# Selective scan and path choice on eight cores: a last group of one tile with the mixing folded into its weights, and x of two chunks made under one table load

## Chip, cores and metric

One Trainium2 chip, all 8 cores. Each core computes one of the 8 sequences and nothing passes between cores. The metric is the device time of the slowest core in microseconds, as the median of several runs.

## What is computed

Each core has a sequence of 1024 tokens by 128 channels. A state-space block comes first, then a block that chooses one of 9 small two-layer networks for each token, each with its residual and layer norms:

```python
h = (hidden - mu) * rsqrt(var + EPS) * norm_w + norm_b
x, z = split(h @ in_proj_w.T)                  # 256 channels each
x = silu(causal_conv(x, conv_w, 4 taps) + conv_b)
dt, Bm, Cm = split(x @ x_proj_w.T, [64, 80])
dt = softplus(dt @ dt_proj_w.T + dt_proj_b)
hstate = exp(dt * A) * hstate + (dt * x) * Bm  # 256 channels x 16 states, token by token
y = sum(hstate * Cm) + x * D
x = _layernorm(x0 + (y * silu(z) @ out_proj_w.T + x0))
x_mixed = mix[0] * x[t-1] + mix[1] * x[t] + mix[2] * x[t+1]
scores = tanh(x_mixed @ Wo1 + bo1) @ Wo2 + bo2
idx = argmax(scores)                           # one of 9 paths
collapsed = (x_mixed @ W1[idx] + b1[idx]) @ W2[idx] + b2[idx]
out = _layernorm(x + (_layernorm(x + collapsed) * gamma + beta))
```

All is float32, but for the one-hot choice, which is bfloat16.

## The kernel before

The 1024 tokens are cut into five chunks, `CH = [152, 248, 248, 248, 128]`. I count them as first to fifth; in the code and in names like x(2) they are c = 0 to 4. A chunk has 8 units of work (`W`): 2 blocks of 128 channels by 4 groups of states (`NG`). For each unit ScalarE writes the decays exp(dt A) to PSUM (`decays`, L823, four instructions), VectorE or GpSimd writes the products (dt x) B (`product_with_b`, L1155 or L975), VectorE scans over time (`scan`, L1172; 996 elements to a partition, 612 in the first chunk and 516 in the fifth), GpSimd multiplies the states with C (`times_c`, L996), and TensorE sums over the states (`sum_states`, L550). VectorE then multiplies by silu(z) (`gate`, L1180).

A chunk is prepared while the one before is scanned. TensorE transposes the normalised tokens (`transpose_tokens`, L455) and makes x as four shifted matmuls to a block of channels (`project_xa`, `project_xb`, L460), ScalarE applies silu (`silu_x`, L749); then come the projections dbl, dt and z, and softplus in parts on ScalarE, VectorE (`softplus_small`, L1080 and L1083) and GpSimd (`softplus_sum`, L1003 and L1008). dt, dt x, B and C go through DRAM to be spread over partitions.

Behind a chunk comes the second block, in groups of tiles of 128 tokens: projection (`project_out`, L561 and L566), first norm, transposition (`transpose_x1`, L575), mixing as three matmuls with diagonals (`mix_tokens`), the columns of the ninth path and of the scores (`hidden_last`), tanh, scores, `choose` on VectorE, `choice`, `masks` of the chosen path, `hidden` for the other eight paths (L603), `keep_chosen`, second matmul (`second`, L651 and L655), norms 2 and 3, store. `FFN_TILES` says which two tiles each chunk from the second on brings to that block. For the last group VectorE does the mixing itself (`mix_last`). `norm2` adds x + beta from PSUM for the earlier groups, and from `x1b`, which GpSimd makes, for the last two.

Silu and tanh need another activation table than the rest. So ScalarE does them in windows (`silus`): one load (L883), silus and tanh, one load back (L896). Seven such windows stand in the loop; the prologue and the last tanh (L938, L941) have loads of their own.

The order is written by hand. A step is half a unit, `q`. Each engine walks through all q and emits what the tables place there: `BEFORE` for what prepares a chunk, `PAST`, `NEAR` and `LAST` for what follows a chunk (the second to last and the last chunk have tables of their own):

```python
def before(c, name):
    return 2 * W * c + BEFORE[name] + LATE * (c == 1 and name != "PROJ_B")
def past(c, name):
    return 2 * W * (c + 1) + (PAST, NEAR, LAST)[max(0, c - NC + 3)][name]
```

PSUM jobs take turns in banks in the same order (`bank_orders`, `take`); the last group also uses the banks of the decays once the scans are over (`LASTBANK`).

Of the kernel before, what the change touches and what calls it, by code (L numbers as in the profile page):

```python
# [6 lines left out]
bf16 = mybir.dt.bfloat16  # L7
ALU = mybir.AluOpType
# [16 lines left out]
CH = [152, 248, 248, 248, 128]  # L25
# [27 lines left out]
BEFORE = dict(TRANSPOSE=-27, PROJ_XA=-23, PROJ_XB=-21, SILU=-19, PROJ_DBL=-18, PROJ_DT=-17, SOFT=-14, POOL_SOFT=-13,  # L53
              PROJ_Z=-13, PROJ_B=-7)
PAST = dict(GATE0=-3, GATE1=2, OUT=3, STAT1=3, ROOT1=4, NORM1=5, X1T=6, MIX=7, HB=11, HA=14, HA_ACT=14, SCORES=14,
            CHOOSE=15, CHOICE=15, KEEP=17, DVE_KEEP=17, SECOND=20, STAT2=24, ROOT2=23, NORM2=26, ROOT3=33, NORM3=34,
            OUT3=34)

NEAR = dict(X1B=9, GATE0=-5, GATE1=1, OUT=2, STAT1=4, ROOT1=5, NORM1=6, X1T=6, MIX=10, HB=11, HA=13, HA_ACT=14,
            SCORES=12, CHOOSE=13, CHOICE=17, KEEP=19, DVE_KEEP=17, SECOND=21, STAT2=21, ROOT2=23, NORM2=26, ROOT3=28,  # L60
            NORM3=37, OUT3=40)
LAST = dict(X1B=5, GATE0=-6, GATE1=0, OUT=4, STAT1=3, ROOT1=2, NORM1=4, X1T=6, MIX0=4, MIX=6, TABLE=10, HB=11, HA=13,
            HA_ACT=13, SCORES=13, CHOOSE=11, CHOICE=17, KEEP=20, DVE_KEEP=21, SECOND=26, STAT2=23, ROOT2=33,
            NORM2=26, ROOT3=37, NORM3=44, OUT3=24)
# [80 lines left out]
def build(nc, x_in, head_in, convw_in, mid_in, tail_in, out):  # L145
# [6 lines left out]
    with ExitStack() as ctx:  # L152
# [1248 lines left out]
```

## Time and profile before

| | us |
|---|---|
| median of 3 runs | 197.52 (197.08 to 197.58) |
| time of the profiled execution | 197.65 |
| its span, slowest core (4) | 195.9 |
| spans of the 8 cores | 190.4 to 195.9 |
| busy of the span: TensorE matmuls, VectorE | 73%, 73% |
| ScalarE, GpSimd | 66%, 63% |

The span runs from the first to the last instruction of a core; what is left to the time of the execution lies around it. Busy shares are averages over stages with different limits, so each stage is read for itself. In the profile a scan is called TENSOR_TENSOR_SCAN, a table load ACT_TABLE_LOAD; a float32 matmul appears as two instructions. PE is TensorE, DVE is VectorE, ACT is ScalarE, POOL is GpSimd, SP issues the DMAs. In the order of the instructions below a scan is a SCALAR_TENSOR_TENSOR, and a float32 matmul counts once.

### The profile page before, as it was taken

The page shows a single profiled execution, that of the slowest core. Times are in us where ns is not written, and L with a number is a line of the kernel's source. Part 1 is how long each engine was busy: PE and PEld are TensorE (multiplying, and loading weights), DVE is VectorE, ACT ScalarE, POOL GpSimd, SP SyncE. Part 2 cuts the span into 40 slices and gives each one's busy share as a digit, 9 for nine tenths or more (in the row PEclk, how much of TensorE's full clock was granted, in tenths as well). Part 3 has the DMA queues.
Part 4 walks back from the last instruction along what each step waited for, and adds up shares of the span by engine and source line. Part 5 has one row for each costly group of instructions (what it writes and reads, how often), then busy time and mean ns, then how long its engine had stood idle before and what let it go on. Part 6 is the DMA issues. An engine that isn't in the chain of part 4 may idle for free. (4 is left out here: it accounts for less than half of the span.)

```text
span 195.9 us, 2602 instructions; the slowest of 8 cores (190.4 to 195.9 us)
## 1 busy us (share of the span) xinstructions
PE 142.8 (73%) x760; PEld 91.0 (46%) x760; DVE 142.9 (73%) x244; ACT 129.1 (66%) x310; POOL 124.1 (63%) x99
## 2 busy tenths in 40 slices
PE   5885948599594599471799387985697977696760
PEld 2384834356371175250455355662264844394450
DVE  4446954681799999689998468999977788637323
ACT  4256954984897658893577998539939479428611
POOL 0079142597968999997999885699794694010000
PEclk9999965557958559998557975799655999555555
DMA  4913451869484891073891003351000000000000
GB/s 77 292 58 99 112 81 53 190 160 225 117 172 115 166 234 46 6 180 74 196 240 42 0 3 110 99 140 31 0 0 3 27 2 0 3 27 2 0 27 27
DMA packets 10000, 16.82 MB, mean 86 GB/s; under 512 B 2017, under 2 KB 6785, under 8 KB 9986
## 3 DMA queue, kind: packets, MB, share of 16 engines
q1 hardware_dynamic: 9986, 16.65, 35.2%
q8 instruction: 6, 0.10, 0.2%
q14 instruction: 8, 0.07, 0.1%
HBM read 14.05 MB, written 2.60 MB: 85 GB/s over the span
## 5 line engine op out<-in xcount | busy, mean ns | idle before, releaser
L1172 DVE TENSOR_TENSOR_SCAN st<-dec,st 128x996 f32<-128x996 f32 (+2 forms) x40 | 74.0, 1862 | 17.4 <-ACT dec L823 17.1
L996 POOL TENSOR_TENSOR yc<-st,bc_rep 128x992 f32<-128x992 f32 (+2 forms) x39 | 69.6, 1791 | 23.3 <-DVE st L1172 23.1
L823 ACT ACTIVATE dec<-dt_rep,head 128x248 f32<-128x248 f32 (+2 forms) x156 | 58.8, 422 | 9.7 <-DVE st L1172 9.6
L550 PE MATMUL by_bank<-yc,mid 128*32 128x248 f32 (+2 forms) x320 | 28.3, 451 | 12.5 <-POOL yc L996 11.0
L975 POOL TENSOR_TENSOR st<-du_rep,bc_rep 128x992 f32<-128x992 f32 (+2 forms) x18 | 35.5, 1970 | 1.3 <-DMA du_rep<-du_rows 1.3
L460 PE MATMUL bank<-ht,wcx 128*128 128x248 f32 (+2 forms) x80 | 22.0, 440 | 0.7 <-ACT ht L736 0.7
L460 PEld LDWEIGHTS bank<-ht,wcx 128*128 128x128 f32 x80 | 17.5, 258 | 5.6 <-issue 3.1
L1155 DVE TENSOR_TENSOR st<-du_rep,by_bank 128x992 f32<-128x992 f32 (+2 forms) x18 | 18.3, 1014 | 1.7 <-DMA du_rep<-du_rows 1.7
L550 PEld LDWEIGHTS by_bank<-yc,mid 128*32 128x32 f32 x320 | 8.2, 127 | 24.2 <-POOL yc L996 14.2
L535 PE MATMUL by_bank<-xd,mid 32*128 32x248 f32 (+2 forms) x20 | 8.1, 549 | 4.5 <-DVE st L1144 3.1
L832 ACT ACTIVATE rs<-mv,eps 128x2 f32<-128x2 f32 (+1 forms) x14 | 4.1, 291 | 10.9 <-DVE mv L1067 10.7
L547 PE MATMUL by_bank<-u,diag_d 128*128 128x248 f32 (+2 forms) x20 | 7.1, 444 | 4.7 <-DVE zs L1180 4.7
L883 ACT ACT_TABLE_LOAD x7 | 9.0, 1283 | 0.1
L896 ACT ACT_TABLE_LOAD x7 | 9.0, 1283 | 0.1
L535 PEld LDWEIGHTS by_bank<-xd,mid 32*128 32x128 f32 x20 | 5.0, 292 | 7.7 <-issue 6.4
L1080 DVE SCALAR_TENSOR_TENSOR sp_t<-sp_t,sp_y 128x496 f32<-128x496 f32 (+1 forms) x4 | 7.4, 1862 | 1.4 <-ACT sp_t L787 1.4
L1003 POOL TENSOR_TENSOR dtv<-dtv,sp_t 128x496 f32<-128x496 f32 (+1 forms) x4 | 4.4, 1108 | 6.2 <-DVE sp_t L1083 6.2
L513 PE MATMUL bank<-xd,mid 97*128 97x248 f32 (+1 forms) x16 | 4.9, 434 | 4.2 <-ACT xd L772 4.2
L839 ACT ACTIVATE x1t<-bank 128x256 f32<-128x256 f32 (+1 forms) x5 | 1.7, 343 | 9.3 <-PE bank L575 9.3
L566 PE MATMUL bank<-tail,zs 128*128 128x128 f32 x32 | 7.3, 393 | 0.3 <-DVE zs L1180 0.3
L603 PE MATMUL bank<-xm,tail 128*128 128x256 f32 x12 | 5.3, 584 | 3.0 <-ACT u L749 3.0
L547 PEld LDWEIGHTS by_bank<-u,diag_d 128*128 128x128 f32 x20 | 4.6, 255 | 6.0 <-DVE zs L1180 5.6
(171 smaller groups left out, 248.9 us busy)
## 6 DMA issues: line engine op xcount, KB each, us to landing
bc_rep<-bc_rows SPq DMA_DIRECT2D x12, 248.0 KB, 4.4
dt_rep<-dt_rows SPq DMA_DIRECT2D x24, 124.0 KB, 4.1
du_rep<-du_rows SPq DMA_DIRECT2D x24, 124.0 KB, 4.4
tail<-in_tail SPq DMA_DIRECT2D x1, 800.0 KB, 9.1
dt_rows<-dtv SPq DMA_DIRECT2D x6, 124.0 KB, 1.9
du_rows<-duv SPq DMA_DIRECT2D x6, 124.0 KB, 2.1
bc_rep<-bc_rows SPq DMA_DIRECT2D x4, 152.0 KB, 3.3
bc_rep<-bc_rows SPq DMA_DIRECT2D x4, 128.0 KB, 2.8
```

The costliest lines, as they stand in the source:

```text
L460: last = mm(cols, wcx[:, i, k * P:(k + 1) * P], ht[:, START[c] + i:START[c + 1] + i], start=i == 0, stop=i == DC - 1)
L535: last = mm(b_bank[:, i * CH[c]:(i + 1) * CH[c]], bsel[DR:DR + 2 * DS, i, :], xd[DR:DR + 2 * DS, c % 2, 0:CH[c]], start=True, stop=True)
L547: mm(y, diag_d[:, k, :], u[:, k, tok(c)], start=True, stop=False)
L550: last = mm(y_bank[DW * j:DW * j + DW, 0:CH[c]], ssum[:, :], products_of(s)[:, j, :], start=False, stop=n == NG - 1)
L823: last = activate(cols[:, j, 1:], times[:, j, :], ACT.Exp, scale=a_cols[:, J * k + j, n:n + 1])
L883: table("silu_and_others")
L896: table("natural_log_exp_and_others")
L975: tt(segments(s)[:, :, 1:], replicas(du_rep, c)[:, :, k, :], bc_of(c)[:, 0, n, :].unsqueeze(1).broadcast_to([P, J, CH[c]]), ALU.mult).then ...
L996: tt(products_of(s), segments(s)[:, :, 1:], bc_of(c)[:, 1, n, :].unsqueeze(1).broadcast_to([P, J, CH[c]]), ALU.mult).then_inc(cmul_done, 1)
L1080: steps.did(stt(t_, t_, 1.0, y, ALU.subtract, ALU.subtract))
L1155: tt(segments(s)[:, :, 1:], replicas(du_rep, c)[:, :, k, :], b_bank[:, i * CH[c]:(i + 1) * CH[c]].unsqueeze(1).broadcast_to([P, J, CH[c]]) ...
L1172: nc.vector.tensor_tensor_scan(states, dec[s % 2][:, 0:size], states, 0.0, ALU.mult, ALU.add).then_inc(scan_done, 1)
```

## The change

- Chunks of 156, 248, 248, 248 and 124 tokens.
- The groups of the second block are tiles 0 and 1, tiles 2 to 4, tiles 5 and 6, tile 7. The mixing of a group's last token needs the token behind it, so the projection, norm and transposition of the third and fourth chunk also take 4 rows of the next tile (`EXTRA`, `x1e`).
- For the group of tile 7 nothing mixes the tokens. GpSimd scales w1 by each of the three mixing rows (`w1m`, at q = 40), and TensorE multiplies the three shifted columns of x with the three copies.
- x of the fourth chunk (c = 3) is transposed and made at once with the third chunk's, and its silu stands in the same window (`EARLY`). The tanh of the first group is moved into the window of the fifth chunk's x. Five windows are left of seven.
- The group of three tiles is too wide for one bank, so its hidden columns and masks stand in two (`parts`). x1b now also serves the second group.
- The projection starts with its first block of channels as soon as that one is gated (`OUT0`, `OUT`), the sums of the second matmul start with x ahead of the rest (`SECOND0`), and the second copy of the choice has a place of its own (`CHOICE8`).
- All tables of places and banks are new, as `SOFT=-15` for -14 and `PROJ_DBL=-19` for -18.

```diff
-CH = [152, 248, 248, 248, 128]
+CH = [156, 248, 248, 248, 124]
-TR_TILES = [(0, 2), (2, 4), (4, 6), (6, 7), (7, 8)]
-FFN_TILES = [None, (0, 2), (2, 4), (4, 6), (6, 8)]
+TR_TILES = [(0, 2), (2, 4), (4, 6), (6, 8)]
+EXTRA = {2: 4, 3: 4}
+FFN_TILES = [None, (0, 2), (2, 5), (5, 7), (7, 8)]
...
-BEFORE = dict(TRANSPOSE=-27, PROJ_XA=-23, PROJ_XB=-21, SILU=-19, PROJ_DBL=-18, PROJ_DT=-17, SOFT=-14, POOL_SOFT=-13,
+BEFORE = dict(TRANSPOSE=-24, PROJ_XA=-23, PROJ_XB=-23, SILU=-19, PROJ_DBL=-19, PROJ_DT=-17, SOFT=-15, POOL_SOFT=-13,
...
-LASTBANK = dict(HB=2, HA=3, scores=4, choice=5, MA=2, MB=4, Y=6)
+EARLY = dict(TRANSPOSE=17, PROJ_XA=14, PROJ_XB=14, SILU=16)
+LASTBANK = dict(out=3, HB=3, HA0=5, scores=6, choice=2, MA0=6, MB=5, Y=4)
+MIXW = 40
...
-    return 2 * W * c + BEFORE[name] + LATE * (c == 1 and name != "PROJ_B")
+    return 2 * W * c + BEFORE[name] + LATE * (c == 1 and name != "PROJ_B") - EARLY.get(name, 0) * (c == NC - 2)
...
+            def project_out(c, ks):
+                if 0 in ks:
+                    if c == 0:
+                        pe.wait_ge(tail_loaded, 16)
+                    take("out", c)
+                    pe.wait_ge(x_loaded[0 if c == 0 else 1 if c == 1 else 2], 16)
+                cols = bank_of("out", c)[:, :].rearrange("p (i m) -> p i m", m=DM)
+                if 0 in ks:
+                    for i, (t, rows, _) in enumerate(out_rows(c)):
+                        mm(cols[0:rows, i, :], ident2[:, 0:rows], xt[:, t, :], start=i == 0, stop=False)
+                for k in ks:
+                    pe.wait_ge(gate_done, BLK * c + k + 1)
+                    for i, (t, rows, _) in reversed([*enumerate(out_rows(c))]):
+                        last = mm(cols[0:rows, i, :], g[:, k, t * P:t * P + rows], wo[:, k, :], start=False,
+                                  stop=k == BLK - 1 and i == 0)
...
-            def mixed(c):
-
-                pe.wait_ge(*(freed("mix", c) if c < NC - 1 else (x1_mixed, 2)))
-                return mixed_of(c)
+            def hidden_block(dst, c, cols):
+
+                if c < NC - 1:
+                    pe.wait_ge(*freed("mix", c))
+                    return mm(dst, w1[:, cols], mixed_of(c), start=True, stop=True)
+                pe.wait_ge(*freed("x1t", c))
+                pe.wait_ge(w1m_ready, 1)
+                a = FFN_TILES[c][0] * P
+                for i in range(3):
+                    last = mm(dst, w1m[:, i, cols], x1t[:, a + i:a + i + width(c)], start=i == 0, stop=i == 2)
+                return last
...
+            def hidden_window(c):
+
+                near = [w for w in loads if 0 <= w - past(c, "HB") <= 4]
+                return min(near) if near else past(c, "HB")
...
+                if q == MIXW:
+                    for i in range(3):
+                        last = ts(w1m[:, i, :], w1, mix[:, i:i + 1], None, ALU.mult)
+                    last.then_inc(w1m_ready, 1)
...
-                if c >= NC - 2:
-                    dve.wait_ge(x1b_ready, c - NC + 3)
+                if c >= X1B_FROM:
+                    dve.wait_ge(x1b_ready, c - X1B_FROM + 1)
...
-                        if c == NC - 1 and q == past(c, "MIX0"):
-                            dve.wait_ge(*freed("x1t", c - 1))
-                            mix_last(slice(0, P - 1))
-                        if c == NC - 1 and q == past(c, "MIX"):
-                            dve.wait_ge(*freed("x1t", c))
-                            mix_last(slice(P - 1, 2 * P))
```

Three places of the new order. The first is TensorE in the first chunk, around x of the third (L455 transpositions, L486 z, L535 B, L460 x, L547 and L550 sums, L497 dbl), before:

```order
L455 MATMUL bank<-head,hn 128x128 x2
L550 MATMUL by_bank<-yc,mid 32x152 x4
L486 MATMUL bank<-ht,head 128x248 x2
L550 MATMUL by_bank<-yc,mid 32x152 x4
L535 MATMUL by_bank<-xd,mid 128x248 x2
L460 MATMUL bank<-ht,wcx 128x248 x4
L550 MATMUL by_bank<-yc,mid 32x152 x4
L460 MATMUL bank<-ht,wcx 128x248 x4
L547 MATMUL by_bank<-u,diag_d 128x152
L550 MATMUL by_bank<-yc,mid 32x152 x8
L497 MATMUL bank<-u,mid 96x248 x2
L513 MATMUL bank<-xd,mid 128x248 x2
```

and now (L495, L526, L575, L500, L587 and L590, L537 are the same steps):

```order
L526 MATMUL bank<-ht,head 128x248 x2
L495 MATMUL bank<-head,hn 128x128 x2
L590 MATMUL by_bank<-yc,mid 32x156 x4
L495 MATMUL bank<-head,hn 128x128 x2
L575 MATMUL by_bank<-xd,mid 128x248 x2
L500 MATMUL bank<-ht,wcx 128x248 x8
L590 MATMUL by_bank<-yc,mid 32x156 x4
L500 MATMUL bank<-ht,wcx 128x248 x8
L587 MATMUL by_bank<-u,diag_d 128x156
L590 MATMUL by_bank<-yc,mid 32x156 x4
L537 MATMUL bank<-u,mid 96x248 x2
```

Both transpositions stand ahead of x(2), and eight matmuls of x(3) stand between x(2) and dbl(2).

The second is VectorE in the fourth chunk, around the softplus of the fifth (L1080 and L1083) and the keep of the first group (L1219, L1222), before:

```order
L1172 SCALAR_TENSOR_TENSOR st<-dec,st 128x996
L1219 TENSOR_TENSOR hid<-hid,bank 128x512
L1222 TENSOR_TENSOR hid<-hid,bank 32x256
L1180 TENSOR_TENSOR zs<-by_bank,zs 128x248
L1080 SCALAR_TENSOR_TENSOR sp_t<-sp_t,sp_y 128x2x128
L1083 SCALAR_TENSOR_TENSOR sp_t<-sp_ln,ln_one,sp_t 128x2x128
L1172 SCALAR_TENSOR_TENSOR st<-dec,st 128x996
```

and now:

```order
L1243 SCALAR_TENSOR_TENSOR st<-dec,st 128x996
L1166 SCALAR_TENSOR_TENSOR sp_t<-sp_t,sp_y 128x2x124
L1169 SCALAR_TENSOR_TENSOR sp_t<-sp_ln,ln_one,sp_t 128x2x124
L1300 TENSOR_TENSOR hid<-hid,bank 128x2x256
L1303 TENSOR_TENSOR hid<-hid,bank 32x256
L1251 TENSOR_TENSOR zs<-by_bank,zs 128x248
L1243 SCALAR_TENSOR_TENSOR st<-dec,st 128x996 x2
```

The softplus stands right behind the scan, ahead of keep and gate.

The third is TensorE behind the last sum, before:

```order
L561 MATMUL bank<-xt,ident 128x128
L566 MATMUL bank<-tail,zs 128x128 x2
L644 MATMUL bank<-x,head 128x128 x2
L651 MATMUL bank<-tail,hid 128x128 x4
L655 MATMUL bank<-tail,hid 128x128 x2
L575 MATMUL bank<-head,x 128x128
L596 MATMUL dec<-xm,tail 64x256
L610 MATMUL dec<-head,ones 128x9 x2
L613 MATMUL dec<-head,tanh_t 128x9 x2
L603 MATMUL dec<-xm,tail 128x256 x2
L623 MATMUL dec<-ident,hot 9x128 x2
L632 MATMUL dec<-oh_t,pathsel 128x256 x2
```

and now:

```order
L604 MATMUL dec<-xt,ident 128x128
L608 MATMUL dec<-tail,zs 128x128 x2
L696 MATMUL bank<-x,head 128x128 x2
L710 MATMUL bank<-tail,hid 128x128 x4
L714 MATMUL bank<-tail,hid 128x128 x2
L617 MATMUL bank<-head,x 128x128
L696 MATMUL dec<-x,head 128x128
L640 MATMUL dec<-x1t,w1m 64x128 x3
L660 MATMUL by_bank<-head,ones 128x9
L663 MATMUL by_bank<-head,tanh_t 128x9
L640 MATMUL dec<-x1t,w1m 128x128 x6
L673 MATMUL dec<-ident,hot 9x128
```

The masks of the group before (L632, now L684) stand ahead of the last sum now, and the last group's first matmuls read x1t and w1m.

## Rows read from the trace of the kernel before

**Rows 1.** The page's granted clock of TensorE, 40 slices of 4.9 us.

```profile
PEclk9999965557958559998557975799655999555555
```

**Rows 2.** VectorE in order of time: start us, us, what; in brackets idle before, releaser.

```profile
53.41 2.23 DVE L1172 TENSOR_TENSOR_SCAN st<-dec,st 128x996 f32<-128x996 f32 x1 [1.06 <-ACT dec L823]
...
81.41 2.23 DVE L1172 TENSOR_TENSOR_SCAN st<-dec,st 128x996 f32<-128x996 f32 x1 [1.79 <-ACT dec L823]
...
84.60 3.78 DVE L1080 SCALAR_TENSOR_TENSOR sp_t<-sp_t,sp_y 128x496 f32<-128x496 f32 x1
...
110.14 2.23 DVE L1172 TENSOR_TENSOR_SCAN st<-dec,st 128x996 f32<-128x996 f32 x1 [3.24 <-ACT dec L823]
...
116.12 2.23 DVE L1172 TENSOR_TENSOR_SCAN st<-dec,st 128x996 f32<-128x996 f32 x1 [1.72 <-ACT dec L823]
...
120.12 0.42 DVE L1180 TENSOR_TENSOR zs<-by_bank,zs 128x248 f32<-128x248 f32 x1 [0.61 <-PE by_bank L550]
120.45 0.42 DVE L1080 SCALAR_TENSOR_TENSOR sp_t<-sp_t,sp_y 128x256 f32<-128x256 f32 x1
```

**Rows 3.** ScalarE in order of time, 44 to 75 us.

```profile
48.64 0.83 ACT L749 ACTIVATE u<-bank,head 128x248 f32<-128x248 f32 x2 [2.88 <-PE bank L460]
...
49.99 1.28 ACT L896 ACT_TABLE_LOAD   x1
51.28 0.18 ACT L820 ACTIVATE dec<-zeros 128x4 f32<-128x4 f32 x1
...
74.51 1.28 ACT L883 ACT_TABLE_LOAD   x1
```

**Rows 4.** TensorE in order of time, x of the third chunk.

```profile
42.28 3.68 PE L460 MATMUL bank<-ht,wcx 128*128 128x248 f32 x8
...
46.56 2.04 PE L460 MATMUL bank<-ht,wcx 128*128 128x248 f32 x8
```

**Rows 5.** GpSimd in order of time, 85 to 121 us.

```profile
85.73 2.12 POOL L996 TENSOR_TENSOR yc<-st,bc_rep 128x992 f32<-128x992 f32 x1
...
100.79 2.30 POOL L975 TENSOR_TENSOR st<-du_rep,bc_rep 128x992 f32<-128x992 f32 x1
...
112.44 0.21 POOL L987 COPY st<-st 128x16 f32<-128x16 f32 x1 [0.90 <-DVE st L1172]
...
118.43 2.12 POOL L996 TENSOR_TENSOR yc<-st,bc_rep 128x992 f32<-128x992 f32 x1 [1.46 <-DVE st L1172]
```

**Rows 6.** GpSimd in order of time, the constants of the start.

```profile
16.58 1.99 POOL L1028 TENSOR_SCALAR diag_mix<-head 128x128 f32<-128x128 f32 x3
18.52 0.61 POOL L1031 CAST pathsel<-tail 128x384 bf16<-128x384 f32 x1
```

**Rows 7.** Windows view, fifth chunk: busy us of PE, PEld, DVE, ACT, POOL; granted clock.

```profile
147.00:168.00 21.00, 16.97 (x131) 11.57 (x131) 16.90 (x38) 16.82 (x51) 12.25 (x11) 0.83 0.03 7
```

**Rows 8.** All engines in order of time, from the last scan on.

```profile
166.81 1.23 DVE L1172 TENSOR_TENSOR_SCAN st<-dec,st 128x516 f32<-128x516 f32 x1 [0.51 <-ACT dec L823]
...
169.55 0.29 DVE L1180 TENSOR_TENSOR zs<-by_bank,zs 128x128 f32<-128x128 f32 x1 [0.78 <-PE by_bank L550]
...
176.08 0.48 PE L575 MATMUL bank<-head,x 128*128 128x128 f32 x1
...
177.55 1.28 ACT L938 ACT_TABLE_LOAD   x1
...
179.25 0.47 ACT L851 ACTIVATE tanh_t<-dec,head 32x256 f32<-32x256 f32 x1 [0.41 <-PE dec L596]
...
180.94 2.07 PE L603 MATMUL dec<-xm,tail 128*128 128x256 f32 x4
...
182.94 0.38 PE L623 MATMUL dec<-ident,hot 128*9 128x128 bf16 x2
...
186.28 1.91 PE L651 MATMUL by_bank<-tail,hid 128*128 128x128 f32 x8
...
189.38 0.50 DVE L1063 BATCH_NORM_STATS2 bn<-by_bank 128x6 f32<-128x128 f32 x2 [3.32 <-PE by_bank L655]
```

More of the change, by code:

```diff
@@ L594, in hidden_last @@
             def hidden_last(c):
                 bank = take("HB", c)
-                mm(bank[0:2 * PW, 0:2 * P], w1[:, 2 * P:2 * P + 2 * PW], mixed(c), start=True, stop=True
-                   ).then_inc(full_sem("HB", c), 1)
+                hidden_block(bank[0:2 * PW, 0:width(c)], c, slice(2 * P, 2 * P + 2 * PW)
+                             ).then_inc(full_sem("HB", c), 1)
             def hidden(c):
-                bank = halves(take("HA", c), 2 * P)
-                cols = mixed(c)
-                for k in range(2):
-                    last = mm(bank[:, k, :], w1[:, k * P:(k + 1) * P], cols, start=True, stop=True)
@@ L604, in hidden @@
-                last.then_inc(full_sem("HA", c), 1)
+                for name, ks in parts(c, "HA"):
+                    take(name, c)
+                    for i, k in enumerate(ks):
+                        last = hidden_block(blocks_of(name, c, ks)[:, i, :], c, slice(k * P, (k + 1) * P))
+                    last.then_inc(full_sem(name, c), 1)
             def scores(c):
                 bank = take("scores", c)
-                for i in range(2):
+                tiles = width(c) // P
+                for i in range(tiles):
@@ L626, in masks @@
             def masks(c):
-                bank = halves(take("MA", c), 2 * P)
-                pe.wait_ge(choice_copied, FFNS.index(c) + 1)
-                if c == FFNS[0]:
-                    pe.wait_ge(pathsel_ready, 1)
-                for k in range(2):
-                    last = mm(bank[:, k, :], pathsel[PW:PW + PATHS, k, :], oh_t[PW:PW + PATHS, :],
-                              start=True, stop=True)
-                last.then_inc(full_sem("MA", c), 1)
+                chosen = oh_t[PW:PW + PATHS, 0:width(c)]
@@ new lines, in second_first, with second @@
+                    if c < X1B_FROM:
+                        plus = bank[:, (2 + i) * DM:(3 + i) * DM]
+                        mm(plus, ident[:, :], x1[:, t, :], start=False, stop=False)
+                        mm(plus, ones[0:1, :], beta[0:1, :], start=False, stop=False)
+            def second(c):
+                bank = bank_of("Y", c)
+                a, b = FFN_TILES[c]
+                cols = [bank[:, i * DM:(i + 1) * DM] for i in range(b - a)]
+                for name, ks in parts(c, "MA"):
+                    pe.wait_ge(*freed(name, c))
+                    for i in range(b - a):
+                        for k in ks:
+                            mm(cols[i], hid[:, k, i * P:(i + 1) * P], w2[:, k, :], start=False, stop=False)
@@ L870, in copy_choice, with copy_choice_again @@
+            def copy_choice_again(c):
+                act.wait_ge(*full("choice", c))
+                rows, cols = slice(PW, PW + PATHS), slice(0, width(c))
+                activate(hid8[rows, cols], bank_of("choice", c)[rows, cols], ACT.Copy
                          ).then_inc(free_sem("choice", c), 1)
             last_group = FFNS[-1]
-            windows = sorted({before(c, "SILU") for c in range(1, NC)} | {past(c, "HB") for c in FFNS[:-1]})
+            loads = {before(c, "SILU") for c in range(1, NC)}
@@ L875, in z_window @@
+            def hidden_window(c):
+                near = [w for w in loads if 0 <= w - past(c, "HB") <= 4]
+                return min(near) if near else past(c, "HB")
+            windows = sorted(loads | {hidden_window(c) for c in FFNS[:-1]})
             def z_window(c):
```

248 lines of the change are left out of this document (134 added, 114 removed).

## The prediction

> **What bounds the kernel now.** I read the slices of the page first, then VectorE, GpSimd, ScalarE and TensorE in order of time, then the stretch behind the last scan. Times are those of the profiled execution, core 4: a span of 195.9 us in 197.65 us.
>
> The work has three characters. Up to 53 us the first chunk is a row of short steps that wait for each other, and from 29 to 44 us TensorE's granted clock is at its lower level (0.5, 1.2 GHz) [rows 1]. The first scan of the second chunk starts at 53.41 and waits for its decays [rows 2]. Those stand on ScalarE behind a table load, x of the third chunk, which had to wait 2.88 us for TensorE, and a load back [rows 3]. TensorE made that x in two pieces of 3.68 and 2.04 us, the second at the upper clock [rows 1, 4].
>
> From 53 to 147 us VectorE and GpSimd are both nearly full. VectorE waits 1.79, 3.24 and 1.72 us for decays at 81.41, 110.14 and 116.12. It also loses time in the softplus: its first instruction takes 0.42 us for 256 columns while GpSimd stands still, but 3.78 us for 496 columns at 84.60, across a multiply of GpSimd that began after it [rows 2, 5].
>
> Behind the last scan (end 168.04) there is a chain of 27.9 us to the end of the span: gate, projection, transposition, mixing, tanh, choice, masks, second matmul, two norms, for two tiles at a time, with TensorE at the lower clock throughout [rows 1, 8].
>
> **Step 1, x of the fourth chunk with the third's: +4.6 us.** The new order puts eight further convolution matmuls on TensorE ahead of the dbl projection of the third chunk, and ScalarE's window waits for them. Before, x(2) started at 42.28 and ScalarE read it at 48.64. After, both transpositions come ahead of it, and it starts some 0.7 us later, of which most comes back at the upper clock. x(3) then takes twice the 2.04 us piece, 4.1 us, and its two silus 0.6 more (the two of x(2) took 0.83) [rows 3, 4]. By the walk: x(2) read at 48.8, x(3) at 53.4, load back from 54.7 to 56.0, decays at 58.0, and the scan of 53.41 starts there. GpSimd and VectorE have nothing else to do meanwhile. Below: +4.0, if the 0.7 comes back whole. Above: +8, if all of x(3) runs like the 3.68 piece.
>
> **Step 2, the windows that go: -1.8 and -2.7 us.** The window at 74.51 disappears, and with it the wait of 1.79 at 81.41. The two windows around 103 and 110 us become one, behind the decays of the scan that waited 3.24. The next scan then waits about 2.3: a window of 5.3, the dbl copy, the hidden copies and its own decays stand against two scans, the choice and a product on VectorE. Against 3.24 + 1.72 that is -2.7 [rows 2, 3]. Four loads of 1.28 go in all, but only these waits were paid for them. Work follows a load at once: 49.99 + 1.28, next at 51.28 [rows 3]. The Trainium skill (ScalarE: Activation LUTs, What ACT_TABLE_LOAD costs) adds a drain of about 1.38 us to every load; as an estimate by it the pair saved near 110 us would give 2.8 us more and the sum would be 193.3. The trace disagrees: no such gap follows a load here.
>
> **Step 3, GpSimd and the softplus: +2.6 us.** GpSimd gets three scalings of w1 (128x320) in the third chunk. No row has them. Above: 1.99 for three of 128 columns, scaled to 320, 5.0. Below: at the cast's 0.61 for 384 columns, 1.5 for all three. I take 0.66 for the first 128 columns and the multiply's 2.1 ns for each of 192 more, 1.05 each, 3.1 us: the nearest row is the same operation, but its start-up is not to be scaled [rows 5, 6]. GpSimd is some 4.6 us late from step 1, its instructions of the second chunk having no gap, and now over 5. The product of 100.79 then ends near 110.7, about where its scan is now: hidden, just. But the softplus of the fifth chunk, free at 120.45, now meets a busy GpSimd. Its first instruction waits for half a GpSimd instruction (1.1), its second for a whole one (2.1), 3.2 in all; the gate's wait of 0.61 goes in exchange [rows 2, 5]. The fourth chunk's softplus is held about as before. From 0 to +4.5.
>
> **Step 4, the fourth chunk: 0.** Four-row pieces (statistics, aggregation, normalisation) add 0.8 us to VectorE, x1b for three tiles 1.1 to GpSimd; some 2 us of waits on VectorE cover them. From -1.2 to +1.
>
> **Step 5, the fifth chunk: +1.3 us.** Its FFN group now has three tiles. VectorE is busy for 16.9 of 21 us [rows 7]. The third tile adds two statistics, two aggregations and two fused passes, at most 0.3 each, 1.6 in all; the keep of 384 columns in two halves adds 0.5, the four-row pieces 0.8, scans shorter by 4 tokens give back 0.3. That is 2.6 on a stage with 4.1 idle, and I let half through. From 0 to +3, since the passes that now read x1b from SBUF can be held by GpSimd as at 84.60.
>
> **Step 6, the tail: -5.4 us.** All from the end of the last scan. The last gate ends at 1.8, after 2.7: masks and keep of the group before now come ahead of it. The projection has its own bank and one matmul behind the gate, and ends 0.8 sooner than now. The second matmul of the group before, 3.9 us, still stands ahead of the transposition, which ends at 8.5, after 7.9. VectorE's mixing and one 256-column matmul, 2.2 us together, become three matmuls of 128 columns, 1.4. But the load at 177.55 stands behind the root of the group before; it ends at 10.8, after 10.2, and tanh starts at 11.2, after 10.2: **the load, not the mixing, is what is late next**. Scores and tanh of one tile save 0.65. Six matmuls instead of two (2.8 for 2.07) stand ahead of the choice, which starts at 14.9, after 13.9. It is copied ahead of the hidden columns, and masks and keep are half as wide: the second matmul starts at 18.2, after 15.8. It takes 3.1 for two tiles, 1.5 for one: statistics at 21.3, after 17.3. Norms and store of one tile save 1.4 more [rows 8]. So 27.9 becomes 22.5. From -4.0 to -6.5.
>
> **Sum:** 4.6 - 1.8 - 2.7 + 2.6 + 0 + 1.3 - 5.4 = -1.4 on 197.65, or 196.25; the median of the runs is 0.13 lower, so **196.1 us**. Four tokens moved from the last chunk to the first cost nothing: the first waits, it doesn't scan.
>
> **Rivals.**
> VectorE goes first: the softplus now stands right behind a scan. If it always gets in ahead of GpSimd's multiply, which waits for the same scan, the 3.2 of step 3 go: 192.9. Against: GpSimd will be late and busy, and at 84.60 VectorE was held even by a multiply that began after it [rows 2, 5]. The Trainium skill (SBUF: State Buffer, Who interferes with whom) has it that whichever starts first holds the shared ports for its whole instruction while the other blocks; an estimate by it is this rival's. The row at 84.60 disagrees.
>
> GpSimd sets the pace: VectorE gets in only when GpSimd has run dry. Then the fifth chunk is late by 4.6 + 3.1 - 2.4 (GpSimd's own waits at 112 and 118 us) - 1.2 of step 4, or 4.1, and the time is 197.5; with scalings of 5.0 us, 199.4 [rows 5, 6]. For it: the second chunk has nearly no gap on GpSimd.
>
> **Slower:** TensorE stays at 1.2 GHz through x(3). Price 3.3 us (two pieces of 3.68 for two of 2.04), so 199.4. It decides as soon as x(3) takes over 5.9 us. For it: the clock is 0.5 in the slices from 29 to 44 us. Against: it is 0.9 in the slice from 49 us, and TensorE will be idle less [rows 1, 4].
>
> **Numbers.** Forecast 0.40, own range 194.3 to 198.2; VectorE first 0.20; GpSimd's pace 0.22; clock 0.18. A measurement of this kernel tells 0.3%, or 0.6 us. Faster: three quarters of the forecast, the first rival, a little of the second, 0.52. Within: 0.15. Slower: the clock, half of GpSimd's pace and a rest, 0.33. The range, 192.8 to 200.0, reaches from the fast rival past both slow ones; 2 in 10 stay outside.
>
> **What would show it.** Step 1: ScalarE idle some 4 us between the silus of the first merged window, the first 996-column scan near 58. Step 2: no wait over 2.5 us for decays in the third chunk. Step 3: scalings near 1.05 us each, the last softplus instructions held for over 2 us together. Step 6: 22.5 us from last scan to end, the last tanh right behind its load. I am wrong if that first 996-column scan starts before 55, or if the tail is still over 25.

## The result and the profile after

The changed kernel takes **203.9 us** (median of 4 runs, 203.5 to 204.5), the kernel before 197.3 beside it. The ratio is 1.035, 95% interval 1.032 to 1.038: slower by some 6.6 us. Forecast were 196.1 us and a range from 192.8 to 200.0. The profiled execution took 203.53 us, with a span of 201.7 us on core 4; the spans of the eight cores are 195.8 to 201.7. Where a ratio and a median below don't fit each other, the ratio leaves disturbed runs out and the median doesn't, and where a run has no ratio (e1, e13) too few undisturbed runs were left for one.

To see where a difference sits, I cut each core's span at the starts of its scans (number 0 to 39, eight to a chunk) and took the mean length of each stretch over the eight cores, from VectorE in order of time. In us:

```
              to 0   0-8   8-16  16-24  24-28  28-32  32-36  36-end  tail    sum
before        22.9  29.7   28.7   32.8   16.2   14.9   12.0     9.1  26.4  192.6
after         23.0  31.6   27.8   37.7   18.6   16.0   13.6     9.3  21.5  199.0
difference    +0.1  +1.9   -0.9   +4.9   +2.4   +1.1   +1.6    +0.2  -4.9   +6.4
```

The five chunks are 0-8, 8-16, 16-24, 24-32 and 32 to the end. The last stretch, the tail, gains as forecast. 0-8 and everything from 16 to 36 lose; 8-16 gains a little. Kernels whose code is the same up to a point differ there by up to some 1 us from execution to execution (0-8 is 31.6 in this one and 32.5 in e3 below; 16-24 is 32.0 in e9 and 33.1 in e14), so a small difference between two single executions shows little. On core 4, where the steps of the prediction were worked out, the scans come later by 3.3 us (scan 8), 3.0 (16), 6.4 (24), 9.6 (32) and 11.9 (end of the last), and the tail takes 21.8 us and not 27.9.

The page of the profile after, granted clock of TensorE in 40 slices of 5.0 us:

```profile
PEclk9996695558995555595557655589955888785575
```

ScalarE in the first merged window, in order of time (start, us, what; in brackets idle before and releaser), for [rows 3]:

```profile
43.83 1.28 ACT L963 ACT_TABLE_LOAD   x1
47.97 0.83 ACT L812 ACTIVATE u<-bank,head 128x248 f32<-128x248 f32 x2 [2.85 <-PE bank L500]
51.92 0.83 ACT L812 ACTIVATE u<-bank,head 128x248 f32<-128x248 f32 x2 [3.12 <-PE bank L500]
52.63 0.62 ACT L828 ACTIVATE zs<-zs 128x496 f32<-128x496 f32 x1
53.27 1.28 ACT L976 ACT_TABLE_LOAD   x1
```

TensorE beside it, for [rows 4]:

```profile
41.43 6.50 PE L500 MATMUL bank<-ht,wcx 128*128 128x248 f32 x16
...
48.26 3.62 PE L500 MATMUL bank<-ht,wcx 128*128 128x248 f32 x16
...
80.40 1.97 PE L537 MATMUL bank<-u,mid 128*96 128x248 f32 x4
```

The second silu pair waits 3.12 us for x(3), which ran at TensorE's upper level: 3.62 us for 16 records, after 6.50 for those of x(2).

VectorE, for [rows 2]:

```profile
56.69 2.23 DVE L1243 TENSOR_TENSOR_SCAN st<-dec,st 128x996 f32<-128x996 f32 x1 [4.42 <-ACT dec L886]
...
84.44 2.23 DVE L1243 TENSOR_TENSOR_SCAN st<-dec,st 128x996 f32<-128x996 f32 x1 [1.89 <-ACT dec L886]
...
112.27 0.42 DVE L1251 TENSOR_TENSOR zs<-by_bank,zs 128x248 f32<-128x248 f32 x1 [3.13 <-ACT zs L828]
...
122.55 2.23 DVE L1243 TENSOR_TENSOR_SCAN st<-dec,st 128x996 f32<-128x996 f32 x1 [3.65 <-ACT dec L886]
124.69 0.39 DVE L1166 SCALAR_TENSOR_TENSOR sp_t<-sp_t,sp_y 128x248 f32<-128x248 f32 x1
125.20 2.12 DVE L1169 SCALAR_TENSOR_TENSOR sp_t<-sp_ln,ln_one,sp_t 128x248 f32<-128x248 f32 x1
127.25 0.67 DVE L1300 TENSOR_TENSOR hid<-hid,bank 128x512 f32<-128x512 f32 x1
```

On core 4 the wait at 84.44 answers to that of 1.79 at 81.41 and is no shorter, though the window ahead of it is gone. At 112.27 stands a wait that the kernel before did not have: the gate of the third chunk waits for the silu of its z. At 125.20 the softplus is held (2.12 for 0.48), with the masks' product behind it.

ScalarE around these two places:

```profile
82.41 0.37 ACT L835 ACTIVATE xd<-bank 96x248 f32<-96x248 f32 x1 [4.92 <-PE bank L537]
...
108.71 1.28 ACT L963 ACT_TABLE_LOAD   x1
...
111.54 1.10 ACT L828 ACTIVATE zs<-zs 128x496 f32<-128x496 f32 x2
112.66 1.28 ACT L976 ACT_TABLE_LOAD   x1
117.83 0.27 ACT L835 ACTIVATE xd<-bank 96x124 f32<-96x124 f32 x1 [3.89 <-PE bank L537]
```

Where the window was, ScalarE now waits 4.92 us for TensorE's dbl projection, which is the row at 80.40 above and ends at 82.37. In the kernel before it had ended at 79.09, 0.27 us ahead of the end of the window (78.08 + 1.28):

```profile
78.01 1.08 PE L497 MATMUL bank<-u,mid 128*96 128x248 f32 x4
```

The same four records took 1.08 us there, at a granted clock of 1.00, and 1.97 us now, at 0.50. z of the third and of the fourth chunk go through silu together at 111.54, in the window of the fifth chunk's x.

GpSimd's scalings, and the tail, all engines:

```profile
100.89 3.21 POOL L1132 TENSOR_SCALAR w1m<-tail,head 128x320 f32<-128x320 f32 x3
...
178.70 1.20 DVE L1243 TENSOR_TENSOR_SCAN st<-dec,st 128x500 f32<-128x500 f32 x1 [0.49 <-ACT dec L886]
...
187.19 0.47 PE L617 MATMUL bank<-head,x 128*128 128x128 f32 x1
...
188.66 1.28 ACT L1020 ACT_TABLE_LOAD   x1
...
189.96 0.36 ACT L918 ACTIVATE tanh_t<-dec,head 32x128 f32<-32x128 f32 x1
...
190.89 2.93 PE L640 MATMUL dec<-x1t,w1m 128*128 128x128 f32 x12
...
196.72 0.30 DVE L1149 BATCH_NORM_STATS2 bn<-dec 128x6 f32<-128x128 f32 x1 [1.03 <-PE dec L714]
```

### The profile page after: what moved, and what is told of

Read it like the earlier page. It is cut to its first block, busy times and chain, and to the rows that moved or that the text cites. A ratio compares the mean times of both kernels' runs of the same rounds, so it can differ in the third digit from the quotient of the medians.

```text
span 201.7 us, 2645 instructions; the slowest of 8 cores (195.8 to 201.7 us)
## 1 busy us (share of the span) xinstructions
PE 153.8 (76%) x778; PEld 96.9 (48%) x778; DVE 143.8 (71%) x245; ACT 124.0 (61%) x306; POOL 128.0 (63%) x103
## 3 DMA queue, kind: packets, MB, share of 16 engines
q1 hardware_dynamic: 9986, 16.63, 33.7%
## 4 chain that ended last, share of the span: by engine, by line
PE 47%; ACT 23%; DVE 20%; issue 9%; DVEq 0%; ACTq 0%
PE bank L500 9%; DVE st L1243 9%; ACT dec L886 7%; PE by_bank L590 5%; PE bank L635 3%; PE bank L627 3%; PE bank L608 3%; PE by_bank L575 2%; DVE st L1226 2%; PE bank L537 2%; PE bank L553 2%; PE dec L559 2%; PE by_bank L587 2%; DVE st L1215 2%; PE bank L604 1%
## 5 line engine op out<-in xcount | busy, mean ns | idle before, releaser
L1057 POOL TENSOR_TENSOR st<-du_rep,bc_rep 128x992 f32<-128x992 f32 (+2 forms) x18 | 35.5, 1971 | 0.4 <-DMA du_rep<-du_rows 0.4
L590 PE MATMUL by_bank<-yc,mid 128*32 128x248 f32 (+2 forms) x320 | 29.3, 461 | 3.1 <-POOL yc L1078 3.1
L500 PE MATMUL bank<-ht,wcx 128*128 128x248 f32 (+2 forms) x80 | 22.4, 458 | 0.7 <-ACT ht L799 0.7
L500 PEld LDWEIGHTS bank<-ht,wcx 128*128 128x128 f32 x80 | 19.2, 281 | 4.3 <-issue 1.5
L587 PE MATMUL by_bank<-u,diag_d 128*128 128x248 f32 (+2 forms) x20 | 8.4, 516 | 12.9 <-DVE zs L1251 12.9
L590 PEld LDWEIGHTS by_bank<-yc,mid 128*32 128x32 f32 x320 | 8.6, 128 | 13.9 <-issue 6.4
L895 ACT ACTIVATE rs<-mv,eps 128x2 f32<-128x2 f32 (+2 forms) x14 | 4.1, 294 | 13.9 <-DVE mv L1264 9.3
L587 PEld LDWEIGHTS by_bank<-u,diag_d 128*128 128x128 f32 x20 | 4.5, 268 | 16.3 <-DVE zs L1251 15.7
L575 PE MATMUL by_bank<-xd,mid 32*128 32x248 f32 (+2 forms) x20 | 7.5, 512 | 3.4 <-DVE st L1226 1.8
L635 PE MATMUL bank<-xm,tail 128*128 128x256 f32 (+3 forms) x18 | 8.7, 598 | 1.2 <-ACT hid L929 0.7
L1251 DVE TENSOR_TENSOR zs<-by_bank,zs 128x248 f32<-128x248 f32 (+2 forms) x10 | 3.6, 355 | 7.7 <-PE by_bank L590 4.6
L608 PE MATMUL bank<-tail,zs 128*128 128x128 f32 (+1 forms) x36 | 9.0, 387 | 0.0
L526 PE MATMUL bank<-ht,head 128*128 128x248 f32 (+2 forms) x20 | 6.0, 434 | 3.6 <-ACT dtv L852 3.6
L608 PEld LDWEIGHTS bank<-tail,zs 128*128 128x128 f32 (+1 forms) x36 | 6.2, 232 | 3.8 <-issue 3.3
L627 PE MATMUL bank<-x1t,diag_mix 128*128 128x256 f32 (+1 forms) x18 | 7.9, 596 | 0.0
L835 ACT ACTIVATE xd<-bank 96x248 f32<-96x248 f32 (+1 forms) x4 | 1.4, 347 | 10.3 <-PE bank L537 10.3
L575 PEld LDWEIGHTS by_bank<-xd,mid 32*128 32x128 f32 x20 | 4.5, 265 | 6.5 <-issue 6.0
```

The lines of the kernel that those rows point to most:

```text
L500: last = mm(cols, wcx[:, i, k * P:(k + 1) * P], ht[:, START[c] + i:START[c + 1] + i], start=i == 0, stop=i == DC - 1)
L575: last = mm(b_bank[:, i * CH[c]:(i + 1) * CH[c]], bsel[DR:DR + 2 * DS, i, :], xd[DR:DR + 2 * DS, c % 2, 0:CH[c]], start=True, stop=True)
L587: mm(y, diag_d[:, k, :], u[:, k, tok(c)], start=True, stop=False)
L590: last = mm(y_bank[DW * j:DW * j + DW, 0:CH[c]], ssum[:, :], products_of(s)[:, j, :], start=False, stop=n == NG - 1)
L608: last = mm(cols[0:rows, i, :], g[:, k, t * P:t * P + rows], wo[:, k, :], start=False, stop=k == BLK - 1 and i == 0)
L627: last = mm(bank[:, 0:width(c)], diag_mix[:, i, :], x1t[:, a + i:a + i + width(c)], start=i == 0, stop=i == 2)
```

## The experiments

Theory A: the merge of the two windows is what costs, by a later first scan, by a wait for TensorE where the removed window was, and by the late silu of z. Theory B: the middle loses by the regrouped second block and the folded weights. Stretches below are means of the eight cores, as in the table above.

**e1, a window of its own for x of the fourth chunk.** `-EARLY = dict(TRANSPOSE=17, PROJ_XA=14, PROJ_XB=14, SILU=16)`, `+EARLY = dict()`.

> The changed kernel with x of the fourth chunk put back into a window of its own (one more pair of table loads); the regrouped feed-forward, the folded weights and every other step stay. Theory A (the merge is what cost: it starts the first 996-column scan 3.3 us later, takes away the window behind whose loads ScalarE's copy of the fourth chunk's low-rank rows used to stand, and makes the silu of the third chunk's z wait for a late window): the first 996-column scan is back near 53.5, the gate of the third chunk waits under 0.5 us, and the time falls by 5 to 8 us, to 196-199. Theory B (the three-tile group and the folded weights in the middle are what cost, the merge only carries its 3.3 us): 200-201.5, with scans 24 and 32 still more than 3 us later than before's against scan 8.

Measured: 197.0 us (4 runs, 194.7 to 199.7) beside 197.5 for the kernel before. 0-8 is 29.4 and 16-24 is 32.9, both as before the change, 7.0 us less than in the change together; the medians differ by 6.9. But 24-28 is 20.3, longer than with the merge. There, on core 4, VectorE shows:

```profile
112.42 2.23 DVE L1243 TENSOR_TENSOR_SCAN st<-dec,st 128x996 f32<-128x996 f32 x1 [1.35 <-ACT dec L886]
114.57 5.08 DVE L1166 SCALAR_TENSOR_TENSOR sp_t<-sp_t,sp_y 128x248 f32<-128x248 f32 x1
119.78 0.48 DVE L1169 SCALAR_TENSOR_TENSOR sp_t<-sp_ln,ln_one,sp_t 128x248 f32<-128x248 f32 x1
120.17 0.68 DVE L1300 TENSOR_TENSOR hid<-hid,bank 128x512 f32<-128x512 f32 x1
```

An operation of 0.39 us is held for 4.7, while GpSimd ran these, the first of which began before it:

```profile
112.98 2.10 POOL L1078 TENSOR_TENSOR yc<-st,bc_rep 128x992 f32<-128x992 f32 x1
115.04 2.27 POOL L1057 TENSOR_TENSOR st<-du_rep,bc_rep 128x992 f32<-128x992 f32 x1
117.28 2.10 POOL L1078 TENSOR_TENSOR yc<-st,bc_rep 128x992 f32<-128x992 f32 x1
```

**e2, the dbl projection and its copy one step later.** `-PROJ_DBL=-19`, `+PROJ_DBL=-18`.

> The changed kernel with one step of the table put back: the low-rank projection and its copy on ScalarE one half-step later in every chunk, as before. Theory A: part of the 1.89 us of waiting before the scan at 84.44 is that copy's wait for TensorE (4.92 us idle); behind the first decays of that step it waits less: 0.5 to 1.5 us faster, 202.4-203.4. Theory B: the same TensorE chain sets both places, 203.9 within 0.3.

Measured: 204.7 us, ratio 1.037 (1.034 to 1.041). 16-24 is 38.2. Theory A missed in this part: the place of the copy isn't what costs. The time is 0.8 us above the change's; theory B had it equal within 0.3.

**e3, a window of its own for z of the third chunk.** `-windows = sorted(loads | ...)`, `+windows = sorted(loads | {29} | ...)`.

> The changed kernel with a table window of its own for the silu of the third chunk's z at the half-step where before had the window for x of the fourth (two loads, 2.56 us, and one silu of 496 columns; x of the fourth stays with the third's). Theory A: the 3.13 us wait of the gate goes, the first window costs ScalarE 3 us at a place where it was idle 4.9 us for TensorE anyhow: 2.5 to 5 us faster, 199-201.5. Theory B (the gate's wait only moves to the next wait for decays): 203-204.

Measured: 200.2 us, ratio 1.016 (1.008 to 1.023), 3.7 us less than the change. 16-24 is back at 32.6. ScalarE in it:

```profile
77.45 1.28 ACT L963 ACT_TABLE_LOAD   x1
78.75 0.62 ACT L828 ACTIVATE zs<-zs 128x496 f32<-128x496 f32 x1
79.38 1.28 ACT L976 ACT_TABLE_LOAD   x1
82.27 0.37 ACT L835 ACTIVATE xd<-bank 96x248 f32<-96x248 f32 x1 [1.60 <-PE bank L537]
```

The window of 3.2 us is back, and the copy behind it starts at 82.27, where it started at 82.41 without. So in the changed kernel a window at this place costs nothing: it stands in a wait for TensorE. The 4.9 us of 16-24 are the late silu of z. The gate's wait, 2.96 to 3.13 us on every core of the change, is gone on all eight. The wait for decays ahead of scan 24, 3.65 us on seven cores of the change, falls to 1.35 to 1.46 on six, but is still 3.44 on core 4. 24-28 is 21.0 for 18.6, as a softplus operation is now held there (3.51 us on core 4), so that less than the 5 us reaches the end.

**e4, the merge alone in the kernel before.** TR_TILES, `EARLY` and the banks of x(3) as in the change (`PROJ_XB=16` for its table), nothing else.

> The kernel before with one part of the change alone: x of the fourth chunk (and the transposes for it) made together with the third's under one table load; its feed-forward groups, weights and other steps as before. Theory A: this alone is slower by most of what is lost, 3 to 7 us: 200.5-204.5, with the first 996-column scan near 57 and a gate of the third chunk that waits for its silu. Theory B: 3.3 us in the first scans less the windows' waits removed: 197-200.5.

Measured: 203.3 us, ratio 1.030 (1.026 to 1.034). 0-8 is 34.7, 16-24 is 34.6, and on core 4 the gate waits 1.70 us for the silu of z. The merge alone loses 5.8 us, without regrouping or folding. It doesn't lose them as in the change: here 5.0 are in 0-8 and 1.8 in 16-24.

**e5 and e6, the softplus behind gate and masks,** in the change and in e1. `-SOFT=-15`, `+SOFT=-14`.

> The changed kernel with one step of the table put back: VectorE's two softplus operations one half-step later, as before, so that in the fourth chunk they stand behind the product with the masks and the gate and not ahead of them; the merged window stays. Theory A (the earlier place lets VectorE's softplus stand beside GpSimd's operations, so that it is held, with the masks' product, the gate and TensorE's next sum behind it: 2.12 us where 0.48 is its own time): the held 1.6 us goes and about half of the 2.5 us between scans 24 and 28 comes back: 1 to 2.5 us faster, 201.4-202.9. Theory B (whatever VectorE does beside GpSimd there is held, only another operation takes it): 203.9 within 0.4.

> The own-window kernel (e1) with the softplus of VectorE one half-step later as well. In e1 the first of the two operations took 5.08 us where 0.39 is its own time, and scans 24 to 28 took 5.2 us longer than in the kernel before. Theory A: it runs unheld behind the gate, and 3 to 4.7 us come back: 191-193.5, faster than the kernel before by 2 to 3 per cent. Theory B: TensorE and the three-tile group set that stretch, and under 1 us comes back: 195-196.5.

Measured: e5 202.3 us, ratio 1.026 (1.024 to 1.028); 24-28 falls from 18.6 to 16.9. e6 195.7 us, ratio 0.991 (0.988 to 0.994), faster than the kernel before, but by less than theory A had it; the time is in theory B's range, yet 24-28 falls by 2.1, from 20.3 to 18.2, and not by under 1. What is left of it on core 4 of e6 is a wait of the masks' product for TensorE, whose masks stand behind a sum that waits 2.45 us for GpSimd:

```profile
118.65 0.69 DVE L1300 TENSOR_TENSOR hid<-hid,bank 128x512 f32<-128x512 f32 x1 [2.29 <-PE bank L684]
```

Between these two, on one chip, the merge costs 6.7 us.

**e7, the folding at another place.** As e6 with `-MIXW = 40`, `+MIXW = 72`.

> As e6, and GpSimd's three scalings of the first weights (3.2 us at the middle of the third chunk) moved to the start of the fifth chunk, where GpSimd has gaps of 1.5 to 3 us between its operations. Theory A (GpSimd's 3.2 us in the third chunk stand beside waits for decays and cost nothing): equal to e6 within 0.4 us. Rival (they push GpSimd's products with C and with them TensorE's sums): 1 to 2.6 us faster than e6.

Measured: 198.5 us, 2.9 slower than e6. Without the scalings the third and fourth chunk are shorter (16-24 32.5 for 33.0, 24-28 16.7 for 18.2), and the same product waits for nothing:

```profile
114.12 0.66 DVE L1300 TENSOR_TENSOR hid<-hid,bank 128x512 f32<-128x512 f32 x1
```

At the new place they cost 5.5 (36-end 14.3 for 8.8): on core 4 GpSimd's next product ends late, VectorE waits 2.00 us at 160.59 for the sum that TensorE makes of it, and at 170.17 another 4.13 us for the scores. Both expectations missed.

**e8, the negative means behind the scan.** As e6 with `-NORM3=32`, `+NORM3=34` in `PAST`. In the change VectorE waits there in order, ahead of the first 500-column scan:

```profile
156.85 0.16 DVE L1206 SCALAR_TENSOR_TENSOR nb<-mv,rs 128x2 f32<-128x2 f32 x1 [2.14 <-ACT rs L897]
```

> As e6, and VectorE's product of negative means of a finished group one step later, behind the scan instead of ahead of it. In the changed kernel it waited 2.14 us for ScalarE's root, and in e1 2.20 us, with the first 500-column scan behind it; that root stands on ScalarE behind the bias copies that wait for TensorE's hidden layer of three tiles. Theory A (the in-order wait is what delays that scan): 1 to 2.2 us faster than e6. Theory B (the scan would wait as long for its decays, which come behind the same copies): equal to e6 within 0.4 us.

Measured: 195.5 us, ratio 0.991 (0.987 to 0.994), no difference from e6. 28-32 falls by 0.5, from 15.9 to 15.4. The scan then waits for its decays, as theory B said:

```profile
147.44 1.20 DVE L1243 TENSOR_TENSOR_SCAN st<-dec,st 128x500 f32<-128x500 f32 x1 [2.05 <-ACT dec L886]
```

**e9, the folding in a true gap.** As e8 with `-MIXW = 40`, `+MIXW = 70`, one step earlier than in e7.

> As e8, and GpSimd's three scalings moved from the middle of the third chunk to the fifth, behind the product with C of its second step, where GpSimd waited 3.2 us for VectorE's scan in e1 (e7 had put them one step earlier, ahead of products that VectorE's scans wait for: +5.4 us there, and 2.0 us less between scans 16 and 28). Theory A (their 3.2 us delay TensorE's sums and with them the masks in the third and fourth chunk, and cost nothing in a true gap): 1.5 to 2.2 us faster than e8, 193.3-194. Theory B (the gap closes when they stand in it, as in e7): 195-198.

Measured: ratio 0.986 (0.979 to 0.994), 1.4% faster than the kernel before; median 195.1, of six runs from 192.5 to 195.9. 16-24 is 32.0 for 33.7 and 24-28 16.4 for 17.6. Together that is 2.9 less. It is the largest such difference: from 16 to 28 e6 and e8, with the scalings there, take 51.2 and 51.3 us, and e7, e9 and e14, without them, 49.2, 48.4 and 49.7. So GpSimd's 3.2 us cost 1.5 to 2.9 in the middle. In the time, e9 isn't told from e8, whose interval overlaps its own; it was expected to be 1.5 to 2.2 us faster. Here 32-36 grows by 0.4:

```profile
150.95 1.15 POOL L1078 TENSOR_TENSOR yc<-st,bc_rep 128x496 f32<-128x496 f32 x1 [2.76 <-DVE st L1243]
152.07 3.20 POOL L1132 TENSOR_SCALAR w1m<-tail,head 128x320 f32<-128x320 f32 x3
155.33 1.15 POOL L1078 TENSOR_TENSOR yc<-st,bc_rep 128x496 f32<-128x496 f32 x1
```

**e10, z of the third chunk with its x, the merge kept.** `PROJ_Z` of that chunk 10 steps earlier, `+z2=1` in `BANK`.

> The changed kernel with the merged window kept and only z of the third chunk projected together with x of that chunk (into the other bank), so that its silu runs in the first merged window and not in the one at the fourth chunk's start. Theory A (the late silu is what costs 4.9 us between scans 16 and 24): that stretch is back from 37.7 to 33-34 us (mean of the cores), the first chunk grows by 0.7 to 2 us: 200.5-202. Theory B (that stretch is long because a window behind whose loads ScalarE's in-order waits for TensorE used to stand is gone): over 36 us there, 203.5-205.5.

Measured: 203.1 us, ratio 1.036 (1.028 to 1.045). 16-24 is 33.8 as theory A said, and no gate waits for a silu: with e3 that shows the silu's place as the cause there, as no window was added. But the time is that of the change and not 200.5 to 202: 0-8 is 34.1, 2.5 more than in the change, and 24-28 is 20.0, 1.4 more. The silu is early at the price of more work ahead of the first decays. The wait ahead of scan 24 is still 3.65 us on four cores, and 1.35 or 1.36 on the others; e6, which has no merge, has 3.65 on three. What decides between the two isn't shown.

**e11, the three tiles in the fourth group.** As e8 with `FFN_TILES = [None, (0, 2), (2, 4), (4, 7), (7, 8)]`, `EXTRA = {3: 4}`.

> As e8, with the three-tile group made of the fourth chunk's tiles and not of the third's (groups of 2, 2, 3, 1 tiles; the table as it is). Theory A (the third tile costs its own 1.6 us between scans 32 and 36, wherever it stands beside the fifth chunk): that stretch falls from 13.6 to 12-12.5 us, and the stretches behind it grow by as much or more: within 1 us of e8 or up to 3 us slower. Rival (a three-tile group costs nothing at the end): 1 to 1.6 us faster than e8.

Measured: 201.9 us, ratio 1.027 (1.020 to 1.034). 28-32 falls to 13.5, 32-36 is 14.3, not 12 to 12.5, and 36-end is 16.8. Theory A missed: the third tile isn't what makes 32-36 longer; it cost 1.9 in 28-32, where e8 has 15.4.

**e12, the merge with its later costs mended.** As e9 with `EARLY` of the change and z as in e10.

> As e9, with the merged window of the change back and z of the third chunk's silu in its first window as in e10: every later cost of the merge that was found is mended. Theory A (what the merge cannot avoid is the later first 996-column scan, about 2 us, less 0.9 us of stretch 8 to 16): 1 to 3 us slower than e9. Rival (a table window saved pays in the end): no slower than e9.

Measured: 199.4 us, ratio 1.012 (1.006 to 1.019). Against e9 0-8 is 34.5 for 29.6, 8-16 28.0 for 29.1, 16-24 33.4 for 32.0. The merge with everything else mended still loses some 4 us by the medians and 5 by these stretches, more than my 1 to 3. x(3) and z of the third chunk both stand ahead of the first decays here.

**e13, the four extra rows projected twice.** As e9; `project_out` also multiplies them into unused columns of the bank.

> As e9, with the output projection of the four extra rows (of the next tile, in the third and fourth chunk) done twice, the second time into unused columns of the same bank. Theory C (an output of four rows costs TensorE as much as one of 128, 1.1 to 1.5 us of the 3.3 that 12 matmuls take at the fourth chunk's end, and VectorE waits for it): scans 32 to 36 grow again by 1 to 1.5 us, from 14.0 to 15-15.5, and the time by 1 to 3 us. Rival (four rows are nearly free, VectorE's wait comes from elsewhere): under 0.4 us there, time as e9 within 0.5.

Measured: 196.0 us, 5 runs from 194.1 to 199.0: as to the time, inconclusive. 32-36 grows by 0.6 to 14.6, between the 1 to 1.5 of theory C and the 0.4 of the rival, and 24-28 by 0.9. TensorE on core 5 shows what four rows cost:

```profile
153.22 0.63 PE L607 MATMUL bank<-xt,ident 128*4 128x128 f32 x2
153.65 0.63 PE L612 MATMUL bank<-tail,zs 128*4 128x128 f32 x2
154.07 1.79 PE L615 MATMUL bank<-tail,zs 128*4 128x128 f32 x6
```

The three pairs of records with four rows start at 153.22, 153.65 and 154.07, so 0.21 us a record. The kernel before has eight records of 128 rows in 1.92 us, six more than the 0.63 of a pair: 0.21 us each as well. So a record costs the same with 4 rows as with 128. The projection of the fourth chunk, in the change and in the kernel before:

```profile
160.55 3.21 PE L608 MATMUL bank<-tail,zs 128*4 128x128 f32 x12
```

```profile
150.81 1.92 PE L566 MATMUL bank<-tail,zs 128*128 128x128 f32 x8
```

VectorE's statistics wait for it, in the change and in the kernel before:

```profile
163.80 0.68 DVE L1260 BATCH_NORM_STATS2 bn<-bank 128x6 f32<-128x128 f32 x3 [2.27 <-PE bank L608]
```

```profile
152.76 0.49 DVE L1063 BATCH_NORM_STATS2 bn<-bank 128x6 f32<-128x128 f32 x2 [1.20 <-PE bank L566]
```

**e14, the statistics behind scan 34.** As e9 with `STAT1=5, ROOT1=5` for 3 in `NEAR`.

> As e9, with VectorE's statistics of the fourth chunk's output (and the root behind them) one step later, behind scan 34 in place of ahead of it. Theory C (scan 34 only stands behind a wait for TensorE of 2.27 us): scans 32 to 36 fall from 14.0 to 12-13 us, and 0.5 to 1.5 us of it is left at the end. Rival (the chain through the normalised output sets the second and third steps behind it, so that a later start costs as much as it gives): equal to e9 or up to 1 us slower.

Measured: 194.4 us (6 runs, 193.3 to 195.6), ratio 0.987 (0.983 to 0.992): the time as e9. 32-36 falls from 14.0 to 12.9, so the scan behind those statistics did stand in their wait. Whether part of that gain reaches the end stays open, as the runs of e9 scatter by more.

## Why the prediction was wrong

**Step 1, x(3) with x(2): right in kind, too high.** +4.6 forecast, +3.3 on core 4, +1.9 as the mean of the cores, and +2.8 in e3, whose first chunk has the same code. The pattern that I named is there: ScalarE waits 3.12 us between the silus (4 forecast), and the scan starts at 56.69 (near 58 forecast). x(2) started at 41.43, earlier than in the kernel before and not 0.7 us later, and x(3) took 3.62 us for my 4.1, so the slower rival (over 5.9) did not happen on core 4. On five of the eight cores the first scan starts at 53.1 to 54.6, below the 55 that I had set as a sign of error; on four of these (0, 1, 3 and 7) x(2) too took 3.62 us and not 6.50.

**Step 2, the windows that go: this step failed.** -1.8 and -2.7 forecast, +0.1 and +1.8 measured on core 4. That is 6.4 us off, where the time missed by 7.8. The first wait stayed (1.89 for 1.79 us). I had put it down to the window ahead of it in ScalarE's order and left out what comes behind: ScalarE needs the dbl projection, which TensorE has only at 82.4 without the window and at 82.2 with one (e3). So the wait of the window was replaced by one for TensorE. In part that is TensorE's clock. With x(3) moved to the first chunk, its granted clock from scan 8 to scan 16 is 0.56 as the mean of the cores, for 0.66 in the kernel before (0.52 to 0.59 in all kernels here with the merge, 0.64 to 0.73 in those without), and on core 4 the dbl projection took 0.9 us longer. As the mean of the cores 8-16 is 0.9 us shorter, but it is so in e3 too, which has a window there. The second pair became 3.13 + 3.65 us where I had forecast some 2.3 in all: the silu of z of the third chunk had stood in the removed window, and its next one comes behind the gate that needs it. e3 and e10 give 5.1 and 3.9 us of 16-24 back by the silu's place alone. I had not asked who waits for the silus that had to move. The 3.13 are this silu's on every core; the 3.65 are so in part only, as e10 and e6 show.

**Step 3, GpSimd: prices right, cover wrong.** The scalings took 1.07 us each (1.05 forecast). I called them hidden, "just"; they cost 1.5 to 2.9 of their 3.2 us (e6 to e9 and e14), since GpSimd is busy for 35.5 of the 38.1 us from scan 16 to scan 24. The softplus was held for 1.6 us in the change (3.2 forecast) and 4.7 in e1, and the place that the change gave it costs 1.7 (e5 against the change) to 2.1 us (e6 against e1).

**Step 4, the fourth chunk, 0 forecast:** it grew by 3.5, 2.4 in 24-28 and 1.1 in 28-32, and that is outside my -1.2 to +1. Of the 2.4 the softplus is 1.7 and the scalings are some 1.0 to 1.5, both of step 3; in 28-32 the third tile cost 1.9 (e11), which I had placed in the fifth chunk, and the negative means at most 0.5 (e8, and that is within the scatter).

**Step 5, the fifth chunk, +1.3 forecast:** it grew by 1.8, a good size for a wrong reason. I counted VectorE's passes for the three tiles. What is waited for is TensorE's projection, 2.27 us for 1.20, whose four extra rows cost as much as 128 (3.21 for 1.92 us); the statistics that stand in this wait cost 1.1 by their place (e14). How much the four rows cost isn't settled: e13, which has them twice, grew by 0.6 in 32-36.

**Step 6, the tail: right.** It takes 21.8 us, 22.5 forecast, after 27.9 [rows 8]. The transposition ends 7.8 us behind the last scan (7.9 forecast), the tanh starts at 10.1 (10.2) and the statistics at 16.8 (17.3). The last tanh starts 0.02 us behind its load, which is what is late there, as the step said.

So the gain of the tail was real, and 6.7 us of merge (e6 against e5), some 2 of softplus and 1.5 to 2.9 of scalings were paid for it. Without the merge, with softplus, scalings and negative means at other places, the change is faster than the kernel before by 1.4% (e9; interval 0.6 to 2.1).

None of the rivals was the case that came. GpSimd's pace (197.5 to 199.4) is the nearest in kind; it lacked the silu. The Trainium skill (SBUF: State Buffer, Who interferes with whom) lets the one that starts first hold the shared ports for its instruction. The row at 124.69 fits, at its own 0.39 us: GpSimd stood still until 124.86. The rows of e1 don't: VectorE's operation was held across two further GpSimd operations that began after it.

## What to carry to other kernels

A window of table loads is only worth removing where the work behind it is ready: look at what the next instruction of that engine waits for, since a removed cost can uncover the next. When a window goes, list everything that was done in it, and for each item the next chance and who waits for it. A gain at the end of a kernel should be tried alone first; here the change is worth 1.4% without the merge and with the rest mended, and the merge costs over twice that.

## What I had not expected of the hardware

An output of 4 rows costs TensorE as much as one of 128: 0.21 us a record in both, with 128x128 moving data (e13 and the kernel before). A VectorE operation of 0.39 us took 5.08 beside three GpSimd operations in a row (e1). The cores of one execution differ in the granted clock at the same place of the program: x(2) took 3.62 us on cores 0, 1, 3 and 7, 5.27 on core 5 and 6.50 on core 4; from 41 to 45 us the granted clock was 1.00 on core 0, 0.62 on core 5 and 0.50 on core 4.
